# A decoder layer on one core: three projections in other iterations, one bank table, and a new order on all engines

## The chip, the cores and the metric

The kernel runs on 1 core of one Trainium2 chip. The metric is the time of one execution on the device in microseconds (us); lower is better. Times of the kernel before come from three runs and from one more execution that was profiled.

## The reference

The inputs are `x` (16 batches x 256 tokens x 256 features, float32), a context of 77 rows of 256 features for each batch, a mask, and float32 weights. The layer is computed in three steps, each on a layer norm of `x` and each added to `x`:

```python
x = x + self_attention(layernorm(x), w_Q, w_K, w_V)            # 16 heads of 16, softmax over 256 keys
x = x + cross_attention(layernorm(x), ctx, ctx, mask, ...)     # 16 heads of 16, 77 keys, with biases and Wo
x = x + ffn(layernorm(x), ...)                                 # top 1 of 8 experts, plus a shared SwiGLU, F = 704
```

The feed forward part routes each token to one of eight experts (`sigmoid` of the chosen score as a gate) and adds a shared expert.

## The kernel before, in words

The first part of the kernel is a software pipeline over the 16 batches. `over_iterations` unrolls 20 iterations; in iteration `i` each stage works on batch `i - stage`. The stages are A = 0 (load and norm of `x`, its transposes, query and key of self attention), B = 1 (self attention, context keys and values, `x1` and its norm, the cross query), C = 2 (cross attention), E = 3 (output projection, `x2`, routing, the up half of the shared expert) and D_ = 4 (the down half, writing the rows). So iterations 4 to 15 hold all stages, 0 to 3 fill the pipeline, 16 to 19 drain it. Behind the loop come 39 expert slots, which gather their tokens, run one expert and scatter the result; the change leaves them as they are.

The products are made in float16 halves: each float32 operand is a high part (made by ScalarE as a copy of the PSUM bank) and a low part (bank minus high, made by VectorE), and a projection runs the terms high x high, low x high and high x low: twelve matmuls in `project_T`. Transposes run on TensorE.

Each engine has a `body(j, i)`: a list of steps, written by hand, that fixes the engine's order. Engines meet through semaphores. Two PSUM banks serve all small products: bank M and bank A. A list per bank (`M_ORDER`, `A_ORDER`) says in what order the uses of a bank follow each other in an iteration, and `Uses.before` and `Uses.after` turn a use into a semaphore count: a use waits until all uses before it in the list have freed the bank. The score banks 0 to 3 are two pairs; `X` counts their uses. Banks 6 and 7 belong to the shared expert.

The steps of this document: `max_pair` computes two heads' scores for a row maximum that VectorE reduces; `max_T` transposes the maxima, ScalarE negates them, and SyncE's queue (SP) moves them as one more row into the stacked queries (`max_row`); `exp_pair` computes the scores again, less their maximum, and ScalarE takes the exponential; `pv_self` multiplies with the values; `heads_T` transposes the heads; VectorE divides (`x1_tile`, `attn_tile`). The stacked copies of query and key parts go through DRAM: `stack_a`, `stack_k2` and `stack_q2` write the parts and read them back in the stacked layout. In the kernel before, `a_xT`, `a_q` and `a_k` (x's transposes, query, key) stand between the exponentials of stage B, all on bank A; `q_cross` (the cross query) is the last step of TensorE in stage B's iteration, on bank M; `values` shares bank A with `attn_T` and `out_part`:

```python
for g in range(H // 2):
    on(B, max_pair, g)
    if g == 0:
        on(E, attn_T)
    if g in (2, 3):
        on(E, out_part, 2 * (g - 2))
        on(E, out_part, 2 * (g - 2) + 1)
    if g == 4:
        on(B, values)
```

Of the kernel before, what the change touches and what calls it, by code (L numbers as in the profile page):

```python
# [53 lines left out]
def frow(ft):  # L54
    return P if ft < FT - 1 else FR


A, B, C, E, D_ = range(5)
# [7 lines left out]
class Batch:  # L66
# [3 lines left out]
    def __init__(self, stage, j, i):  # L70
        self.stage, self.j, self.i = stage, j, i
        self.c = i - stage
        self.par, self.b = self.c % 2, 2 * j + self.c

# [75 lines left out]
def decoder_layer(nc, x, ctx, mask, wq, wk, wv, xq, xbq, xk, xbk, xv, xbv, xo, xbo,  # L150
                  router, w1, w3, w2, s1, s3, s2, out):
    es = ExitStack()
    with es:
# [62 lines left out]
        def weight_parts(n=D):  # L216
# [15 lines left out]
        xa, x1, x2 = part([P, 2, TT, D]), part([P, 2, TT, D]), part([P, 2, TT, D])  # L232
# [82 lines left out]
        x_in = [sem(f"x_loaded{i}") for i in range(2)]  # L315
        ln_v = [sem(f"ln{i}_variance") for i in range(3)]
        ln_r = [sem(f"ln{i}_rstd") for i in range(3)]
# [38 lines left out]
        M_ORDER = [(B, "maxT"), (C, "maxT"), (B, "O0"), (B, "O1"), (B, "T0"), (B, "T1"), (B, "xT"), (B, "q")]  # L356
        A_ORDER = [(E, "attnT"), (E, "out"), (B, "v"), (E, "xT"), (E, "route"), (A, "xT"), (A, "q"),
                   (E, "rank"), (B, "ctxT"), (A, "k"), (B, "k2"), (B, "v2"), (B, "mean"),
                   (C, "P0"), (C, "P1"), (C, "T0"), (C, "T1")]
        M_FREE, M_FULL = Uses(M_ORDER), Uses(M_ORDER, ("O0", "O1"))  # L360
        A_FREE, A_FULL = Uses(A_ORDER), Uses(A_ORDER, ("P0", "P1"))

        X = Uses([(B, f"max{n}") for n in range(4)] + [(C, f"max{n}") for n in range(2)]
                 + [(B, f"exp{n}") for n in range(4)] + [(C, f"exp{n}") for n in range(2)])
        bankA, bankM = BANKS[:, 5, :], BANKS[:, 4, :]

# [35 lines left out]
        LINKS = {A: 2, B: 9, C: 6, E: 18, D_: 1}  # L402
# [60 lines left out]
        def _(sp):  # L463

            sp.dma_start(xa[:, 0], x[0].rearrange("(t p) d -> p t d", p=P)).then_inc(x_in[0], 16)
# [13 lines left out]
            def load(q):  # L479

                plain_wait(sp, x1_done, q.n(1, -1))
                sp.dma_start(xa[:, q.par], x[q.b].rearrange("(t p) d -> p t d", p=P)).then_inc(x_in[q.par], 16)
# [18 lines left out]
            def stack_a(q):  # L501
                plain_wait(sp, a_rd, q.n(A_RD, 0))
                plain_wait(sp, a_free, A_FREE.after(q, "k"))
# [6 lines left out]
            def stack_k2(q):  # L510
                plain_wait(sp, k_rd, q.n(K_RD, 0))
                plain_wait(sp, a_free, A_FREE.after(q, "k2"))
# [13 lines left out]
            def max_row(q, dst, src, sem_):  # L526

                plain_wait(sp, m_free, M_FREE.after(q, "maxT"))
# [16 lines left out]
            def body(j, i, more=True):  # L545
# [1209 lines left out]
```

## Time and profile before

| | |
|---|---|
| median of 3 runs | 1261.5 us (1256.06 to 1261.99) |
| profiled execution: own time | 1260.32 us |
| its span, first to last instruction | 1258.5 us |
| mean granted TensorE clock | 0.943 |
| full iterations of the loop (most of them) | 52.3 us each |

The span lies inside the execution's own time; 1.8 us lie around it. Engines are PE (TensorE matmul), PEld (TensorE weight load), DVE (VectorE), ACT (ScalarE), POOL (GpSimd) and SP (SyncE, here the DMA queue). A line number is a line of the kernel before; in the order of the kernel after, of that kernel. In a timeline a row is a run of like instructions: start, duration, engine, line, operation, output from input, count, and in brackets the idle time of the engine ahead of it with what ended it. The granted clock of a stretch is a share of 2.4 GHz; the two levels are 1.2 and 2.4 GHz.

### The profile page before, as it was taken

The page shows a single profiled execution, that of the slowest core. Times are in us where ns is not written, and L with a number is a line of the kernel's source. Part 1 is how long each engine was busy: PE and PEld are TensorE (multiplying, and loading weights), DVE is VectorE, ACT ScalarE, POOL GpSimd, SP SyncE. Part 2 cuts the span into 40 slices and gives each one's busy share as a digit, 9 for nine tenths or more (in the row PEclk, how much of TensorE's full clock was granted, in tenths as well). Part 3 has the DMA queues.
Part 4 walks back from the last instruction along what each step waited for, and adds up shares of the span by engine and source line. Part 5 has one row for each costly group of instructions (what it writes and reads, how often), then busy time and mean ns, then how long its engine had stood idle before and what let it go on. Part 6 is the DMA issues. An engine that isn't in the chain of part 4 may idle for free. (4 is left out here: it accounts for less than half of the span.)

```text
span 1258.5 us, 26901 instructions
## 1 busy us (share of the span) xinstructions
PE 1038.6 (83%) x9614; PEld 667.2 (53%) x9615; DVE 788.0 (63%) x1891; ACT 494.1 (39%) x896; POOL 413.6 (33%) x520
## 2 busy tenths in 40 slices
PE   1467788878898888988889888888874889999995
PEld 1234455545555555555555555555452667777773
DVE  3643758656585865858657586675564985555552
ACT  3224263434526445253452634526321653223321
POOL 3100244242433424334243442434443233223221
PEclk9577899979999999999999999999887999999997
DMA  5121221343121131221213112120153722121110
GB/s 170 36 69 39 57 45 55 74 164 77 40 82 47 54 73 52 73 47 54 76 42 82 46 54 66 54 69 8 45 150 113 250 60 59 55 60 55 55 51 1
DMA packets 131279, 86.77 MB, mean 69 GB/s; under 512 B 43438, under 2 KB 118847, under 8 KB 131168
## 3 DMA queue, kind: packets, MB, share of 16 engines
q1 hardware_dynamic: 124912, 70.40, 20.0%
q0 software_dynamic: 6256, 14.86, 3.9%
q8 instruction: 73, 1.20, 0.5%
q14 instruction: 38, 0.31, 0.1%
HBM read 58.35 MB, written 27.51 MB: 68 GB/s over the span
## 5 line engine op out<-in xcount | busy, mean ns | idle before, releaser
L1017 ACT ACTIVATE ALL<-BANKS 128x512 f16<-128x512 f32 (+5 forms) x263 | 129.6, 506 | 259.7 <-PE BANKS L610 108.9
L1623 POOL TENSOR_TENSOR ALL<-ALL 128x2 f32<-128x2 f32 x48 | 34.6, 720 | 384.8 <-DVE ALL L1251 384.8
L1322 DVE TENSOR_REDUCE ALL<-BANKS 128x4 f32<-128x1024 f32 x128 | 151.4, 1218 | 12.1 <-PE BANKS L687 12.1
L839 PE MATMUL BANKS<-ALL 128*128 128x256 f16 (+1 forms) x1152 | 151.4, 279 | 6.4 <-DVE ALL L1439 2.7
L963 PE MATMUL BANKS<-ALL 128*128 x936 | 147.4, 314 | 1.3 <-DVE ALL L1561 1.3
L619 PE MATMUL BANKS<-ALL 128*128 128x256 f16 (+1 forms) x768 | 88.3, 269 | 59.7 <-DVE ALL L1268 23.9
L1068 ACT ACTIVATE ALL<-BANKS 128x1024 f32<-128x1024 f32 x128 | 129.3, 1028 | 20.2 <-PE BANKS L705 20.2
L839 PEld LDWEIGHTS BANKS<-ALL 128*128 128x128 f16 (+1 forms) x1152 | 106.5, 101 | 44.0 <-issue 17.3
L963 PEld LDWEIGHTS BANKS<-ALL 128*128 128x128 f16 x936 | 92.0, 98 | 47.0 <-issue 1.7
L619 PEld LDWEIGHTS BANKS<-ALL 128*128 128x128 f16 x768 | 63.2, 103 | 89.7 <-DVE ALL L1268 29.1
L1709 POOL DMA_INDIRECT out<-ALL x39 | 42.4, 1088 | 191.0 <-DVE ALL L1546 172.8
L1648 POOL CAST ALL<-ALL 128x256 f16<-128x256 f32 x96 | 42.2, 439 | 170.6 <-DVE ALL L1433 170.5
L983 PE MATMUL BANKS<-ALL 128*128 (+1 forms) x702 | 88.7, 276 | 2.4 <-DVE ALL L1554 1.8
L1076 ACT ACTIVATE ALL<-BANKS 77x1024 f32<-77x1024 f32 x64 | 65.1, 1019 | 49.3 <-PE BANKS L773 49.3
L854 PE MATMUL BANKS<-ALL 128*128 128x256 f16 (+1 forms) x576 | 79.8, 281 | 4.9 <-POOL ALL L1650 3.1
L1117 ACT ACTIVATE ALL<-BANKS 128x256 f32<-128x256 f32 x96 | 36.7, 382 | 118.9 <-PE BANKS L839 116.8
L1632 POOL TENSOR_SCALAR ALL<-ALL 128x256 f32<-128x256 f32 x64 | 78.0, 1222 | 5.0 <-POOL ALL L1623 3.0
L687 PE MATMUL BANKS<-ALL 48*128 48x256 f16 x512 | 56.8, 292 | 25.1 <-DVE ALL L1322 12.8
L983 PEld LDWEIGHTS BANKS<-ALL 128*128 128x128 f16 (+1 forms) x702 | 65.3, 98 | 19.8 <-issue 12.2
L1205 ACT ACTIVATE ALL<-BANKS 128x384 f16<-128x384 f32 (+2 forms) x117 | 35.6, 377 | 93.0 <-PE BANKS L973 93.0
L719 PE MATMUL BANKS<-ALL 128*32 128x256 f32 x1024 | 69.8, 391 | 0.6 <-ACT ALL L1068 0.4
L1286 DVE TENSOR_TENSOR ALL<-BANKS,ALL 128x512 f16<-128x512 f32 x32 | 22.1, 692 | 75.6 <-ACT ALL L1017 75.6
(175 smaller groups left out, 1813.6 us busy)
## 6 DMA issues: line engine op xcount, KB each, us to landing
ALL<-qk_parts SPq DMA_DIRECT2D x192, 64.0 KB, 2.2
ALL<-in_w SPq DMA_DIRECT2D x16, 704.0 KB, 6.8
qk_parts<-ALL SPq DMA_DIRECT2D x64, 128.0 KB
token_rows<-ALL SPq DMA_DIRECT2D x16, 512.0 KB, 2.8
ALL<-q_parts SPq DMA_DIRECT2D x96, 64.0 KB, 2.4
ALL<-in_w SPq DMA_DIRECT2D x8, 640.0 KB, 8.6
ALL<-in_x SPq DMA_DIRECT2D x16, 256.0 KB, 3.0
q_parts<-ALL SPq DMA_DIRECT2D x32, 128.0 KB, 1.9
```

The costliest lines, as they stand in the source:

```text
L619: last = mm(bank[:, g * step:g * step + width], W[w][:, k, g * P:g * P + P], xT[xp][:, k, 0:width], start=(m == k == 0), stop=(m == 2 and ...
L687: last = mm(score_banks(g)[:, k, t * S:t * S + S], Q1[64 * k:64 * k + KM, q.par, g, t * P:t * P + P], K1[64 * k:64 * k + KM, q.par, g, :], ...
L719: last = mm(bankM[32 * j:32 * j + 32, (w % 2) * S:(w % 2) * S + S], V1[:, t, h, :], P1[:, h % 8, t, :], start=(t == 0), stop=(t == TT - 1))
L839: last = mm(BANKS[0:r, 6 + k, n * S:n * S + S], (S1, S3)[n][w][:, c, f * P:f * P + r], xTp[xp][:, c, :], start=(m == c == 0), stop=(m == 2 ...
L854: last = mm(BANKS[:, 6, t * D:t * D + D], midp[xp][0:r, f, t * P:t * P + P], S2[w][0:r, f, :], start=(m == f == 0), stop=(m == 2 and f == ...
L963: last = mm(BANKS[:, bank + n, 0:FH], gTp[xp][:, q.ring % 2, k, :], experts[:, bass.ds(e + (w * EW + first + k * F + n * FH), FH)], start= ...
L983: last = mm(BANKS[:, 7, 0:D], midTp[xp][0:r, f, :], experts[0:r, bass.ds(e + (w * EW + 2 * W1 + f * D), D)], start=(f == m == 0), stop=(f ...
L1017: act.activation(dst, src, ACT.Copy, scale=scale).then_inc(sem_, 1)
L1068: act.activation(P1[:, at:at + 2].rearrange("p a t s -> p (a t s)"), score_banks(g).rearrange("p a s -> p (a s)"), ACT.Exp, scale=SCALE)\
L1076: act.activation(P2[:, at:at + 2].rearrange("p a t s -> p (a t s)"), score_banks(w, SC).rearrange("p a s -> p (a s)"), ACT.Exp, scale=SCALE)\
L1322: v.tensor_reduce(m1.rearrange("p t (k g) -> p k t g", k=2)[:, :, :, g], score_banks(g).rearrange("p k (t s) -> p k t s", t=TT), AX.X, ALU ...
L1632: ins = g.tensor_scalar(xn[n][:, t, :], src[:, q.par, t, :], mv[:, n, t, 0:1], rstd[:, n, t:t + 1], ALU.subtract, ALU.mult)
```

## The change

The change does the following. Two stages are added, X0 = -2 (load of `x`) and A0 = -1 (statistics and normalisation of `x`, load of the context), so that `x` is normalised one iteration ahead, with three buffers of `x`. `q_cross` moves from stage B to stage C, behind the first two score pairs of the next iteration. `a_xT`, `a_q` and `a_k` move to the stretch of the max reductions. The two bank lists are written anew, `q` of stage A, `v`, `ctxT`, `v2`, `mean`, `xT` and `route` are on bank M now, and the helpers `home`, `take`, `wait_full` and `wait_freed` look up in which list a product stands. The score pairs stand two and two. The order of all five engines is written anew. The addition of epsilon moves from VectorE to GpSimd. `keep_warm` adds products of the identity into bank 7 (28, 7 and 9 in iteration 1, 3 and 3 in iteration 2, 24 behind the loop), whose result nobody reads.

```diff
-A, B, C, E, D_ = range(5)
+X0, A0, A, B, C, E, D_ = range(-2, 5)
...
-        M_ORDER = [(B, "maxT"), (C, "maxT"), (B, "O0"), (B, "O1"), (B, "T0"), (B, "T1"), (B, "xT"), (B, "q")]
...
+        M_ORDER = [(C, "q"), (B, "v"), (A, "q"), (B, "maxT"), (E, "xT"), (E, "route"), (B, "ctxT"), (B, "O1"),
+                   (B, "v2"), (C, "P0"), (B, "mean"), (B, "xT")]
...
+        def home(q, name):
+
+            if (q.stage, name) in A_ORDER:
+                return bankA, a_full, a_free, A_FULL, A_FREE
+            return bankM, m_full, m_free, M_FULL, M_FREE
...
-            def body(j, i, more=True):
+            def body(j, i):
                 on = Iteration(j, i)
-                on(D_, rows)
+                on(C, stack_q2)
                 on(B, row_self)
                 on(C, row_cross)
                 on(A, stack_a)
+                on(A0, load_ctx)
+                on(D_, rows)
                 on(B, stack_k2)
-                on(B, stack_q2)
-                if more:
-                    load(Batch(A, j, i + 1))
-                    load_ctx(Batch(A, j, i + 1))
+                on(X0, load)
...
+            def keep_warm(n):
+
+                for _ in range(n):
+                    mm(BANKS[:, 7, 0:P], ident, ident, start=True, stop=True)
...
+            def take(q, name, *made):
+
+                bank, full, free, _, uses = home(q, name)
+                value = uses.before(q, name)
+                for of, use in made:
+                    _, _, other, _, others = home(of, use)
+                    if other is free:
+                        value = max(value, others.after(of, use))
+                    else:
+                        pe.wait_ge(other, others.after(of, use))
+                at_least(pe, free, value)
+                return bank, full
...
+                    keep_warm(28)
                 on(B, stacks_ready)
...
+                on(B, max_pair, 0)
+                on(B, max_pair, 1)
+                on(C, q_cross)
+                on(D_, ff_down, 0)
+                on(E, attn_T)
+                on(D_, ff_down, 1)
+                on(B, max_pair, 2)
+                on(B, max_pair, 3)
+                on(E, out_part, 0)
...
+                on(B, values)
+                on(B, max_pair, 4)
+                on(B, max_pair, 5)
+                on(A, a_xT)
+                on(D_, ff_down, 2)
+                on(D_, ff_down, 3)
+                on(B, max_pair, 6)
+                on(B, max_pair, 7)
+                on(A, a_q)
+                on(A, a_k)
                 on(C, cross_ready)
...
-                link(ins)
-                v.tensor_scalar(ve[:, n, :], mv[:, n, :, 1], EPS, None, ALU.add).then_inc(ln_v[n], 1)
+                ins.then_inc(ln_v[n], 1)
...
                 plain_wait(g, ln_v[n], q.n(1, 1))
+                g.tensor_scalar(ve[:, n, :], mv[:, n, :, 1], EPS, None, ALU.add).then_inc(ln_e[n], 1)
+                plain_wait(g, ln_e[n], q.n(1, 1))
...
-                on(A, norm, 0, xa)
-                for f in (1, 2, 3):
-                    on(E, ff_parts, f)
+                on(E, ff_parts, 1)
+                on(E, ff_parts, 2)
+                on(E, ff_parts, 3)
+                on(A0, norm, 0, xa)
                 on(E, gate_rows)
+                on(B, rstd_of, 1)
                 on(E, list_tokens)
-                on(B, rstd_of, 1)
+                on(B, bias_x1)
...
+            norm(Batch(A0, 0, -1), 0, xa)
             over_iterations(g, body)
```

Where the rows moved, first place: TensorE in a full iteration, x's transposes and the query product. Before, L610 are the transposes (128x128), L705 the score pairs of the exponentials, and L619 the query product:

```order
L610 MATMUL BANKS<-ALL 128x128 [waits a_bank_free,ln0_normed]
L610 MATMUL BANKS<-ALL 128x128 x3
L705 MATMUL BANKS<-ALL 128x256 [waits score_banks0_free]
L705 MATMUL BANKS<-ALL 128x256 x3
L619 MATMUL BANKS<-ALL 128x256 [waits self_weights_split,a_bank_free]
L619 MATMUL BANKS<-ALL 128x256 x11
```

In the change L638 are the transposes, L888 the down projection, L721 the score pairs of the maxima, and L647 the query and then the key product:

```order
L638 MATMUL BANKS<-ALL 128x128 [waits a_bank_free,ln0_normed]
L638 MATMUL BANKS<-ALL 128x128 x3
L888 MATMUL BANKS<-ALL 128x256 x18
L721 MATMUL BANKS<-ALL 128x256 [waits score_banks0_free]
L721 MATMUL BANKS<-ALL 128x256 x3
L721 MATMUL BANKS<-ALL 128x256 [waits score_banks1_free]
L721 MATMUL BANKS<-ALL 128x256 x3
L647 MATMUL BANKS<-ALL 128x256 [waits self_weights_split,m_bank_free,a_bank_free]
L647 MATMUL BANKS<-ALL 128x256 x11
L647 MATMUL BANKS<-ALL 128x256 [waits self_weights_split,a_bank_free]
L647 MATMUL BANKS<-ALL 128x256 x11
```

One score pair stood between the transposes and the query product, and now 18 matmuls and two pairs do; the key product, which stood a block of other work later, follows at once.

Second place: TensorE where one iteration ends and the next begins. Before, L610 are the transposes of x1, L729 those of the heads, L619 the cross query, L687 the first score pair:

```order
L610 MATMUL BANKS<-ALL 128x128 [waits m_bank_free,ln1_normed]
L610 MATMUL BANKS<-ALL 128x128 x3
L729 MATMUL BANKS<-ALL 128x128 [waits a_bank_free]
L729 MATMUL BANKS<-ALL 128x128 x3
L619 MATMUL BANKS<-ALL 128x256 [waits m_bank_free]
L619 MATMUL BANKS<-ALL 128x256 x11
L687 MATMUL BANKS<-ALL 128x256 [waits score_banks0_free,a_stacks_built]
```

In the change the same are L638, L765, L647 and L721, and L872 is the last up block of the shared expert:

```order
L638 MATMUL BANKS<-ALL 128x128 [waits m_bank_free,ln1_normed]
L638 MATMUL BANKS<-ALL 128x128 x3
L872 MATMUL BANKS<-ALL 64x256 [waits ff_bank1_free]
L872 MATMUL BANKS<-ALL 64x256 x11
L765 MATMUL BANKS<-ALL 128x128 [waits a_bank_free]
L765 MATMUL BANKS<-ALL 128x128 x3
L721 MATMUL BANKS<-ALL 128x256 [waits score_banks0_free,a_stacks_built]
L721 MATMUL BANKS<-ALL 128x256 x3
L721 MATMUL BANKS<-ALL 128x256 [waits score_banks1_free]
L721 MATMUL BANKS<-ALL 128x256 x3
L647 MATMUL BANKS<-ALL 128x256 [waits m_bank_free]
L647 MATMUL BANKS<-ALL 128x256 x11
```

The cross query moved behind two score pairs of the next iteration, and an up block moved between x1's transposes and it.

Third place: SP's queue in the sixth iteration, which loads two experts' weights (`in_w`). Before, the cross query's parts (`q_parts`) and the loads of the next `x` and context stand ahead of the weights, and the rows of the tokens (L542) and the maximum rows (L530) behind them:

```order
L490 DMA q_parts<-ALL 128x2x256 [waits cross_queries_split,c_stacks_built]
L490 DMA q_parts<-ALL 128x2x256
L498 DMA ALL<-q_parts 16x8x256 [waits c_parts_written]
L498 DMA ALL<-q_parts 16x8x256 x5
L482 DMA ALL<-in_x 128x2x256 [waits x1_done]
L486 DMA ALL<-in_ctx 77x256 [waits mask_done]
L487 DMA ALL<-in_mask 128x2x77
L423 DMA ALL<-in_w 128x2x704 x2
```

In the change the cross query's parts (L513, L521) stand behind the weights (L443, L449) and ahead of the maximum rows (L553):

```order
L443 DMA ALL<-in_w 128x2x704 x2
L443 DMA ALL<-in_w 128x5x256
L449 DMA ALL<-in_w 64x256
L513 DMA q_parts<-ALL 128x2x256 [waits cross_queries_split,c_stacks_built]
L513 DMA q_parts<-ALL 128x2x256
L521 DMA ALL<-q_parts 16x8x256 [waits c_parts_written]
L521 DMA ALL<-q_parts 16x8x256 x5
L553 DMA ALL<-ALL 1x8x256 [waits m_bank_free]
L553 DMA ALL<-ALL 1x8x256
```

The cross query's transfers moved from the end of one iteration's list to the head of the next one's, and with it from ahead of the weights to behind them.

## Rows read from the trace of the kernel before

**Rows 1.** The page's first section: busy time, share of the span, instructions

```profile
PE 1038.6 (83%) x9614; PEld 667.2 (53%) x9615; DVE 788.0 (63%) x1891; ACT 494.1 (39%) x896; POOL 413.6 (33%) x520
```

**Rows 2.** Busy time by stretches: iterations 1, 2, 5, 8 and 16

```profile
core 0: us, PE busy (x) PEld busy (x) DVE busy (x) ACT busy (x) POOL busy (x), PEclk, DMA share, GB/s
...
37.70:85.50 47.80, 28.17 (x218) 14.63 (x218) 21.53 (x44) 13.11 (x21) 5.13 (x5) 0.68 0.14 37
85.50:136.70 51.20, 39.37 (x331) 20.00 (x330) 26.42 (x54) 20.26 (x32) 6.27 (x6) 0.70 0.20 52
...
241.50:304.05 62.55, 49.74 (x480) 30.24 (x479) 36.34 (x96) 23.60 (x41) 19.84 (x26) 0.89 0.39 120
...
408.70:461.02 52.32, 45.91 (x480) 28.78 (x479) 36.23 (x95) 23.26 (x41) 19.80 (x26) 1.00 0.23 60
...
829.70:877.30 47.60, 42.41 (x452) 26.33 (x451) 33.43 (x88) 21.54 (x38) 16.79 (x23) 1.00 0.12 31
```

**Rows 3.** Waits of TensorE in 408.70 to 461.02: total us, times, longest

```profile
PE BANKS L628 <- DVE ALL L1372: 1.3, 1, 1.3
PE BANKS L619 <- DVE ALL L1268: 1.3, 1, 1.3
PE BANKS L619 <- DVE ALL L1280: 1.2, 1, 1.2
PE BANKS L619 <- DVE ALL L1272: 0.9, 1, 0.9
```

**Rows 4.** Timeline of TensorE: x's transposes in a full iteration

```profile
431.99 0.66 PE L610 MATMUL BANKS<-ALL 128*128 128x128 f32 x4
```

**Rows 5.** TensorE by line, 408.70 to 461.02: down projection, max score pairs

```profile
L854 PE MATMUL BANKS<-ALL 128*128 128x256 f16 (+1 forms) x36 | 4.8, 274 | 0.0
...
L687 PE MATMUL BANKS<-ALL 48*128 48x256 f16 x32 | 3.5, 274 | 0.3 <-DVE ALL L1322 0.3
```

**Rows 6.** VectorE by line, 408.70 to 461.02: the max reductions

```profile
L1322 DVE TENSOR_REDUCE ALL<-BANKS 128x4 f32<-128x1024 f32 x8 | 9.5, 1219 | 0.2 <-PE BANKS L687 0.2
```

**Rows 7.** Timeline of VectorE: second attention tile, first and last; an expert's subtraction

```profile
407.17 0.25 DVE L1332 RECIPROCAL ALL<-BANKS 128x16 f32<-128x16 f32 x1
...
408.70 0.15 DVE L1367 COPY ALL<-ALL 128x1 f32<-128x1 f32 x1
...
919.09 5.08 DVE L457 TENSOR_TENSOR ALL<-ALL 128x1408 f16<-128x1408 f32 x4
```

**Rows 8.** Timeline of TensorE, drain: cross query, and first use of its stack

```profile
875.90 1.48 PE L619 MATMUL BANKS<-ALL 128*128 128x256 f16 x12 [0.91 <-DVE ALL L1272]
...
887.70 0.44 PE L752 MATMUL BANKS<-ALL 128*128 128x308 bf16 x2 [2.70 <-DMA ALL<-q_parts]
```

**Rows 9.** Timeline of SP's queue: self stack of a full iteration, written and read

```profile
443.87 1.95 SPq L490 DMA_DIRECT2D qk_parts<-ALL  x4
450.75 6.24 SPq L498 DMA_DIRECT2D ALL<-qk_parts  x12
```

**Rows 10.** Timeline of TensorE at five places

```profile
37.72 1.04 PE L687 MATMUL BANKS<-ALL 48*128 48x256 f16 x8 [12.24 <-DMA ALL<-qk_parts]
...
54.28 1.03 PE L705 MATMUL BANKS<-ALL 49*128 49x256 f16 x8 [3.07 <-DMA ALL<-ALL]
...
269.23 0.61 PE L705 MATMUL BANKS<-ALL 49*128 49x256 f16 x4 [6.53 <-DMA ALL<-ALL]
...
447.84 0.70 PE L680 MATMUL BANKS<-ALL 77*128 77x256 f32 x2
...
966.88 0.66 PE L956 MATMUL BANKS<-ALL 128*128 128x128 f32 x2 [11.78 <-DMA ALL<-token_rows,ALL]
```

**Rows 11.** Timeline of GpSimd: tables ready, the bias addition, a slow cast

```profile
16.23 0.10 POOL L1613 MEMSET ALL<- 128x1 f32 x1
...
458.23 1.45 POOL L1639 TENSOR_TENSOR ALL<-ALL 128x512 f32<-128x512 f32 x1
...
919.24 4.66 POOL L1648 CAST ALL<-ALL 64x256 f16<-64x256 f32 x1 [3.08 <-DVE ALL L1433]
```

More of the change, by code:

```diff
@@ L73, in __init__ @@
         self.par, self.b = self.c % 2, 2 * j + self.c
+        self.ring, self.loads = self.c % 3, 16 * (self.c // 3 + 1)
     def n(self, per, more):
@@ L678, in ctx_mean @@
             def ctx_mean(q):
-                a_use(q, "mean")
-                mm(split(bankA[:, 0:D], H), mean77, V2[:, q.par, :, 0:HD], start=True, stop=True).then_inc(a_full, 1)
+                bank, full = take(q, "mean", (q, "v2"))
+                mm(split(bank[:, 0:D], H), mean77, V2[:, q.par, :, 0:HD], start=True, stop=True).then_inc(full, 1)
             def max_pair(q, g):
-                at_least(pe, s_free[g % 2], X.before(q, f"max{g // 2}"))
+                at_least(pe, s_free[g % 2], X[g % 2].before(q, f"max{g // 2}"))
@@ L693, in max_T @@
                 for banks in range(2):
-                    pe.wait_ge(s_free[banks], X.after(q, last_use))
-                m_use(q, "maxT")
+                    pe.wait_ge(s_free[banks], X[banks].after(q, last_use))
+                bank, full = take(q, "maxT")
                 for t in range(TT):
-                    last = pe.transpose(bankM[0:H, t * P:t * P + P], m[:, t, :], ident)
-                last.then_inc(m_full, 1)
+                    last = pe.transpose(bank[0:H, t * P:t * P + P], m[:, t, :], ident)
+                last.then_inc(full, 1)
             def exp_pair(q, g):
-                at_least(pe, s_free[g % 2], X.before(q, f"exp{g // 2}"))
+                at_least(pe, s_free[g % 2], X[g % 2].before(q, f"exp{g // 2}"))
                 for t in range(TT):
@@ L723, in heads_T @@
             def heads_T(q, t):
-                use, bank, full = (a_use, bankA, a_full) if q.stage == C else (m_use, bankM, m_full)
-                src = OT if q.stage == B else OT2
-                use(q, f"T{t}")
+                src, last_use = (OT, "O1") if q.stage == B else (OT2, "P1")
+                bank, full = take(q, f"T{t}", (q, last_use))
                 for w in range(4):
@@ L1326, in normalise @@
             def normalise(q, t, link, scale=None):
-                bank, full, free, nfull, nfree = ((bankA, a_full, a_free, A_FULL, A_FREE) if q.stage == C
-                                                  else (bankM, m_full, m_free, M_FULL, M_FREE))
-                v.wait_ge(full, nfull.after(q, f"T{t}"))
+                bank, free = wait_full(v, q, f"T{t}")
                 heads = split(bank, H)
```

482 lines of the change are left out of this document (245 added, 237 removed).

## The prediction

> **What bounds the kernel now.** I read four views in this order. The page's first section comes first [rows 1]: TensorE is busy 83% of the span and no other engine is above 63%, so TensorE is the one to look at, but 17% of 1258.5 us (about 220 us) is not matmul. The busy time by stretches shows where that lies [rows 2]. In a full iteration of the batch loop, 408.70 to 461.02, TensorE works 45.91 of 52.32 us at a granted clock of 1.00 and is idle for 6.41 us; VectorE works 36.23, ScalarE 23.26, GpSimd 19.80. The two iterations that fill the pipeline (37.7 to 136.7) are different: TensorE works 28.17 of 47.8 and 39.37 of 51.2 us, at a mean clock of 0.68 and 0.70 between the two levels, 1.2 and 2.4 GHz. So there are two kinds of loss: 6.4 us in each full iteration, and 19.6 + 11.8 = 31.4 us of idle time, much of the rest at half clock, in the two filling ones.
>
> Third, the waits of TensorE in that full iteration [rows 3] say what the 6.4 us are. The four longest, 1.3 + 1.3 + 1.2 + 0.9 = 4.7 us, all stand ahead of a projection (values, query, key, cross query), and all end with a VectorE instruction that frees a bank or writes the low half of the input: L1372 is the sum x2, L1268 the low half of x, L1280 the low half of the context, L1272 the low half of x1. The other six, at most 0.4 us each, make up the rest. Fourth, order of time: the transposes of x take 0.66 us [rows 4], then one score pair runs, then the query product waits 1.3 us for the chain transposes, ScalarE copy, VectorE subtraction, although nothing else in the program needs that product so early. TensorE is thus bound by its own order: its program puts too little between a producer and its user.
>
> **The change part by part.** *Query and key products* go to the stretch of the max reductions. Between the transposes of x and the query product there now lie 18 matmuls of the down projection, half of 4.8 us, and two score pairs of 0.4 us [rows 5]: 3.2 us, where the chain needs the 1.3 us wait plus one pair, about 1.7 us, and up to one reduction of VectorE in front of it, 9.5 / 8 = 1.2 us [rows 6]. It fits by 0.3 us. The key product stands directly behind the query product on the other bank, so the 1.2 us go. *Cross query* goes behind the first two score pairs of the next iteration; the last block of the up projection, four transposes and the two pairs (0.9 us) cover its chain, so the 0.9 us go. *Values* now takes the bank that the cross query held, which ScalarE has long emptied: 1.3 us go. *The small waits* (1.7 us) are partly removed, since the two score pairs stand together and the down projection's sum leaves its bank earlier; I leave 0.5 us per iteration for new small waits (the cross heads' last copy on ScalarE, the rank bank). So a full iteration goes from 52.3 to 46.4, 5.9 us less, with bounds of 3 (half of it comes back) and 6.4 (all gone).
>
> *Does another engine become the bound?* VectorE needs 36.2 of 46.4 us. At the seam of two iterations it finishes the second attention tile, 408.85 - 407.17 = 1.7 us [rows 7], after TensorE's last transposes, so its reductions start late; its 9.5 us and the copies between them then end about when TensorE reaches the transposes of the maxima (estimate: 15 us against 16). *The moved epsilon addition* (a VectorE instruction of 0.2 us) becomes one on GpSimd with a wait more; it delays three normalisations by some 0.3 us. I cost it at nothing: the self normalisation is now needed an iteration later, the others have as much TensorE work ahead. If that cover is gone, x3's transposes come 0.3 us late, 4 us in all.
>
> *The cross query's DMA chain* is the one place where the change shortens a distance. Product end to its stacked copy took 887.70 - (875.90 + 1.48) = 10.3 us where TensorE had to wait for it [rows 8]. It now starts after two pairs and the product, 0.9 + 1.5 = 2.4 us into the iteration, and is ready at 12.7. Until the cross scores TensorE has eight pairs, 36 down matmuls and four projections of 1.48 to do, 3.5 + 4.8 + 5.9 = 14.2 us without the output projection and transposes. At least 1.5 us are left, so I cost it at nothing. On the DMA queue that transfer now leads the iteration; what stood there before it (the self stack, 443.87 to 456.99 [rows 9]) now comes behind it and the two row transfers, and still has half an iteration. *The maximum row* needed 3.1 us from transposes to first use in the filling iteration [rows 10]; now two cross blocks, x3's transposes, an up block and the router stand there. *The expert weights* loaded in the sixth iteration held that row for 6.5 us [rows 10] and cost 62.55 - 52.32 = 10.2 us with the half clock behind it; now they stand ahead of the cross query's transfers instead. I take the same 10.2 us; bounds 0 and 16.
>
> *The filling iterations.* Of their 31.4 idle us I take half, 16 us: the query and key products leave the chain between the maximum row and the next iteration, where both had TensorE waiting, but the first of the two stays paced by eight reductions. Against it: GpSimd makes its tables only after a normalisation that has moved ahead of them. They were ready at 16.3 us [rows 11], far ahead of the first scores at 37.7 [rows 10]; now they come some 15 to 18 us later, and the 28 warming matmuls wait for them. One costs between a transpose (0.66 / 4 = 0.17) and half a 256-column float product (0.35) [rows 4, 10], twice that at half clock: 28 are 5 to 20 us. I take 8, of which about 2 delay the first scores and are in the 16. Bounds for the whole filling: a loss of 5 and a gain of 31.
>
> *The drain.* The iteration from 829.7 has 5.2 us idle and no query or key product; I take 3. The last warming group (24) stands in an idle stretch of 11.8 us [rows 10] and I count nothing either way. The 39 expert slots behind it are unchanged.
>
> Sum: 13 iterations (the fourth to the sixteenth) x 5.9 = 76.7, filling 16, drain 3: 95.7 us. The profiled execution took 1260.3 us, 1.2 us under the median of 1261.5 of the runs shown. 1260.3 - 95.7 = 1164.6; I say **1165 us**.
>
> **A rule that speaks against it.** VectorE and GpSimd do hold each other up in this trace: a GpSimd cast of 64x256 took 4.66 us beside VectorE's expert subtraction of 5.08 [rows 7, 11]. The Trainium skill, SBUF — State Buffer, Who interferes with whom, says that a VectorE instruction with two SBUF inputs and a GpSimd instruction that reads SBUF share a port pair as an exclusive lock, the later one blocking fully. By that rule the sum would be the second rival's below.
>
> **The rivals.** *Part of the waits comes back* elsewhere: ScalarE has its exponentials, four copies and the tanh steps close together now, and every 0.3 us by which one is late stops TensorE. For it: the cover of the query product is only 0.3 us. Against it: VectorE and ScalarE have 10 and 23 us to spare. Half the gain is 13 x 2.9 = 38 us less: 1203, or 1190 where a third stays.
>
> *GpSimd holds VectorE at the seam.* The bias addition (1.45 us [rows 11]) now runs beside the attention tiles, whose last step has two SBUF inputs. One such hold per iteration puts VectorE's reductions 1.45 us late; about 1 us of slack is there and 0.5 to 1 us remains: 13 x 0.8 = 10 us, 1175.
>
> *Slower: the cross query's stack comes late.* The queue issues its transfers in the order written. If it reaches that transfer late by one self stack, 13.1 us [rows 9], the cross scores start at 25.8 instead of some 15.5 (estimate: the 14.2 above and the rest), so each iteration waits about 10 us and takes 56.4; 13 x 4.1 = 53 us lost against 19 gained: 1294. It decides against the change from a wait of 5.9 + 19 / 13 = 7.4 us per iteration, a transfer about 10 us late. Against it: the x load that now stands ahead of it waits for x1, which is made some 6 us before the iteration ends. *The change doesn't do what it says:* the products land on other banks but the same instructions free them, the full iterations stay at 52.3, and only filling and drain gain: 1241.
>
> **How the numbers follow.** Chances: the forecast (1146 to 1183) 0.64, part comes back 0.17, the hold at the seam 0.08, no effect in full iterations 0.04, a late stack 0.07, of which 0.03 ends near no change. The range is **1146 to 1203**: the low end is 6.4 us in 13 iterations (83), 31 in filling less what the warming takes (27), drain 4; the high end is the first rival at half. Faster by over 0.5% (about 6 us, about what a measurement of this kernel can tell from no change): 0.64 + 0.17 + 0.08 + 0.04 = 0.93; same 0.03; slower 0.04.
>
> **What would show it.** Right: full iterations of 46 to 47 us with TensorE busy 45.9, no wait over 0.5 us ahead of the four projections, the fourth iteration starting near 121 us instead of 136.7. Wrong: a wait of TensorE on the cross query's transfer in each full iteration, a wait on the maximum row or on ScalarE's exponentials above 1 us, a first score later than 43 us, or VectorE busy without a gap through the reductions.

## The result, and the profile after

The changed kernel takes 1139.9 us (median of 4 runs, 1138.1 to 1142.8), the kernel before 1258.9 beside it: a ratio of 0.9056 [0.9021, 0.9092]. The forecast of 1165 had the direction, but the time lies below the low end of its range, 1146. The profiled execution took 1138.6 us, 1.3 under the median; its span is 1136.7 against 1258.5, 121.8 us less.

The first section of the page after, to be read beside [rows 1]:

```profile
PE 1001.6 (88%) x9762; PEld 698.8 (61%) x9763; DVE 808.9 (71%) x1843; ACT 491.3 (43%) x896; POOL 428.0 (38%) x568
```

TensorE is busy 88% of the span, but its busy time also fell, by 37 us, with 148 matmul records more (the warming). Where the span went is told by the marks of one instruction per iteration, the copy that ends VectorE's second attention tile (L1367 before, L1408 after):

| stretch | before | after | gain |
|---|---|---|---|
| start to the fourth iteration | 135.5 | 118.3 | 17.2 |
| fourth and fifth iteration | 106.0 | 90.4 | 15.6 |
| sixth (expert weights) | 62.5 | 59.0 | 3.5 |
| seventh to sixteenth | 525.7 | 448.2 | 77.5 |
| seventeenth | 47.6 | 46.1 | 1.5 |
| eighteenth to the end | 381.2 | 374.7 | 6.5 |

So 96.6 us come from the 13 full iterations. Busy time by stretches after (the sixth iteration, a full one, the eighteenth; columns as in [rows 2]):

```profile
208.68:267.72 59.04, 45.70 (x482) 30.91 (x479) 37.88 (x92) 23.11 (x42) 20.98 (x29) 0.88 0.48 127
402.16:446.98 44.82, 43.12 (x482) 30.02 (x479) 37.80 (x93) 23.12 (x42) 20.97 (x29) 1.00 0.29 69
...
762.01:798.38 36.37, 27.14 (x266) 18.30 (x263) 23.16 (x57) 16.64 (x26) 19.04 (x22) 0.95 0.24 78
```

A full iteration takes 44.82 us instead of 52.32. TensorE's idle time falls from 6.41 to 1.70 us, which is 4.7 of the 7.5; the other 2.8 are its *busy* time, 43.12 instead of 45.91 for the same products at the same granted clock of 1.00. These are all the waits of TensorE left in that iteration, against [rows 3]:

```profile
PE BANKS L647 <- DVE ALL L1312: 0.8, 1, 0.8
PE BANKS L721 <- DVE ALL L1365: 0.3, 1, 0.3
PE BANKS L647 <- DVE ALL L1307: 0.2, 1, 0.2
PE BANKS L832 <- DVE ALL L1317: 0.2, 1, 0.2
```

The waits ahead of values and key are gone, the query's is 0.2 of 1.3; the cross query still waits 0.8 of 0.9 for the low half of x1 (L1312). VectorE's timeline at the seam, the place where two iterations meet, says why that half is late:

```profile
441.45 0.42 DVE L1376 TENSOR_TENSOR ALL<-BANKS,ALL 128x256 f32<-128x256 f32 x1
441.92 2.05 DVE L1405 SCALAR_TENSOR_TENSOR ALL<-ALL 128x256 f32<-128x256 f32 x1
444.00 0.69 DVE L1312 TENSOR_TENSOR ALL<-BANKS,ALL 128x512 f16<-128x512 f32 x1
...
446.44 0.50 DVE L1405 SCALAR_TENSOR_TENSOR ALL<-ALL 128x256 f32<-128x256 f32 x1
```

The last step of the first attention tile takes 2.05 us, the same step of the second 0.50. GpSimd's timeline there:

```profile
441.39 0.98 POOL L1719 DMA_INDIRECT token_list<-ALL  x1 [0.30 <-issue]
442.39 1.29 POOL L1686 TENSOR_TENSOR ALL<-ALL 128x512 f32<-128x512 f32 x1
```

The bias addition (L1686) ends at 443.68, the long step at 443.97. The same picture stands in every iteration from the fourth to the seventeenth: 2.04 to 2.23 us for the first step, 0.50 for the second. In the kernel before, the two also met, with the addition 0.19 us behind the step, and there it was the addition that grew, to 1.45 us [rows 11]; without such a neighbour it took 1.26:

```profile
458.04 0.51 DVE L1364 SCALAR_TENSOR_TENSOR ALL<-ALL 128x256 f32<-128x256 f32 x1
...
130.98 1.26 POOL L1639 TENSOR_TENSOR ALL<-ALL 128x512 f32<-128x512 f32 x1 [0.85 <-DVE ALL L1351]
```

### The profile page after: what moved, and what is told of

The parts are those of the page before. It is cut to its first block and busy times, and to the rows that moved or that the text cites. A ratio compares the mean times of both kernels' runs of the same rounds, so it can differ in the third digit from the quotient of the medians.

```text
span 1136.7 us, 27274 instructions
## 1 busy us (share of the span) xinstructions
PE 1001.6 (88%) x9762; PEld 698.8 (61%) x9763; DVE 808.9 (71%) x1843; ACT 491.3 (43%) x896; POOL 428.0 (38%) x568
## 5 line engine op out<-in xcount | busy, mean ns | idle before, releaser
L872 PE MATMUL BANKS<-ALL 128*128 128x256 f16 (+1 forms) x1152 | 145.6, 277 | 3.3 <-DVE ALL L1474 2.4
L1111 ACT ACTIVATE ALL<-BANKS 128x1024 f32<-128x1024 f32 x128 | 123.5, 1017 | 23.4 <-PE BANKS L739 23.4
L872 PEld LDWEIGHTS BANKS<-ALL 128*128 128x128 f16 (+1 forms) x1152 | 108.6, 101 | 30.5 <-issue 15.4
L1667 POOL TENSOR_SCALAR ALL<-ALL 128x2 f32<-128x2 f32 x48 | 11.4, 238 | 236.4 <-DVE ALL L1288 236.4
L647 PE MATMUL BANKS<-ALL 128*128 128x256 f16 (+1 forms) x768 | 79.9, 259 | 21.4 <-DVE ALL L1312 13.5
L647 PEld LDWEIGHTS BANKS<-ALL 128*128 128x128 f16 x768 | 62.1, 100 | 43.8 <-DVE ALL L1312 18.0
L1119 ACT ACTIVATE ALL<-BANKS 77x1024 f32<-77x1024 f32 x64 | 65.3, 1021 | 43.4 <-PE BANKS L819 25.4
L888 PE MATMUL BANKS<-ALL 128*128 128x256 f16 (+1 forms) x576 | 77.7, 281 | 5.9 <-POOL ALL L1697 3.2
L1027 PEld LDWEIGHTS BANKS<-ALL 128*128 128x128 f16 (+1 forms) x702 | 64.5, 97 | 19.2 <-issue 12.1
L1471 DVE SCALAR_TENSOR_TENSOR ALL<-ALL,BANKS 128x256 f32<-128x256 f32 x96 | 39.9, 416 | 46.3 <-ACT ALL L1155 46.3
L888 PEld LDWEIGHTS BANKS<-ALL 128*128 128x128 f16 (+1 forms) x576 | 54.9, 100 | 21.3 <-issue 8.4
L1697 POOL TENSOR_TENSOR ALL<-ALL 128x256 f16<-128x256 f32 x96 | 64.6, 673 | 7.8
```

Source lines behind the costliest of these rows:

```text
L647: last = mm(bank[:, g * step:g * step + width], W[w][:, k, g * P:g * P + P], xT[xp][:, k, 0:width], start=(m == k == 0), stop=(m == 2 and ...
L872: last = mm(BANKS[0:r, 6 + k, n * S:n * S + S], (S1, S3)[n][w][:, c, f * P:f * P + r], xTp[xp][:, c, :], start=(m == c == 0), stop=(m == 2 ...
L888: last = mm(BANKS[:, 6, t * D:t * D + D], midp[xp][0:r, f, t * P:t * P + P], S2[w][0:r, f, :], start=(m == f == 0), stop=(m == 2 and f == ...
L1027: last = mm(BANKS[:, 7, 0:D], midTp[xp][0:r, f, :], experts[0:r, bass.ds(e + (w * EW + 2 * W1 + f * D), D)], start=(f == m == 0), stop=(f ...
L1111: act.activation(P1[:, at:at + 2].rearrange("p a t s -> p (a t s)"), score_banks(g).rearrange("p a s -> p (a s)"), ACT.Exp, scale=SCALE)\
L1119: act.activation(P2[:, at:at + 2].rearrange("p a t s -> p (a t s)"), score_banks(w, SC).rearrange("p a s -> p (a s)"), ACT.Exp, scale=SCALE)\
```

## The experiments

All ratios are to the kernel before, measured beside each run. Differences in us between other kernels are of medians; some runs were made on other chips, and the kernel before had medians of 1258.9 to 1260.8 beside them. Lines and iteration times are of one profiled execution each.

**1. Does grouping take busy time from TensorE? The double pairs taken apart.**

```diff
-on(B, max_pair, 2); on(B, max_pair, 3); on(E, out_part, 0); on(E, out_part, 1)
+on(B, max_pair, 2); on(E, out_part, 0); on(E, out_part, 1); on(B, max_pair, 3)
...
-on(B, exp_pair, 0); on(B, exp_pair, 1); on(E, ff_up, 1)
+on(B, exp_pair, 0); on(E, ff_up, 1, (0,)); on(B, exp_pair, 1); on(E, ff_up, 1, (1,))
```

> The changed kernel with six of its eight double score pairs taken apart again (a maxima pair, 128-row matmuls, a maxima pair; the same for the exponentials), same work, same banks. Theory S (each change between 48- or 49-row and 128-row matmuls costs TensorE time of its own; by the timelines 0.33 us for a lone pair against 0.27 in a double one, and 0.09 us on the group in front): TensorE's busy time in a full iteration rises from 43.1 by 6 x 0.15 = 0.9 us to about 44.0, the iteration from 44.8 to about 45.7, the kernel by some 12 to 14 us. Theory W (the busy time fell only because there are fewer waits, each of which leaves the tail of the last matmul, about 0.16 us, counted as busy): busy stays at 43.1 apart from 0.16 for each new wait, and with no new wait the time stays within 3 us.

1158.1 us, 0.9208 [0.9169, 0.9247], 18 us slower than the changed kernel, more than the 12 to 14 expected. In the profile 12 us lie in the 13 full iterations, 1.2 in each of the ten behind the sixth, and the fourth starts 4.6 us later (more on that at the end). A full iteration:

```profile
410.40:456.40 46.00, 44.12 (x481) 29.25 (x479) 37.94 (x92) 23.33 (x42) 20.93 (x29) 1.00 0.26 66
```

Busy time rises by 1.00 us, as theory S has it (each change of shape costs TensorE time), though only two waits are left, which by theory W (only the number of waits sets the busy time) would have lowered it. Two rows of the timeline show part of the price in the changed kernel: twelve matmuls last 1.32 us from start to start when like ones follow, and 1.41 when a score pair does:

```profile
405.23 1.48 PE L832 MATMUL BANKS<-ALL 128*128 128x256 f16 x12 [0.20 <-DVE ALL L1317]
406.55 1.47 PE L656 MATMUL BANKS<-ALL 128*128 128x256 f16 x12
407.96 0.61 PE L721 MATMUL BANKS<-ALL 48*128 48x256 f16 x8
```

The Trainium skill, TensorEngine Tiling (Array Packing), Key Properties, says that changing the tiling mode drains TensorE. In the program the products of a score pair take 48 rows from partition 0 or 64; that going over to them from 128-row products is such a change is argued, not shown. The rows show 0.09 us there.

**2. The grouping alone, in the kernel before.**

```diff
-for g in range(H // 2): on(B, max_pair, g) ...
+on(B, max_pair, 0); on(B, max_pair, 1); on(E, attn_T); ...
-on(B, exp_pair, 0); on(E, ff_up, 3); on(B, exp_pair, 1)
+on(B, exp_pair, 0); on(B, exp_pair, 1); on(E, ff_up, 3)
```

> The kernel before with one thing of the change alone: its score pairs put two and two (eight lone maxima pairs to four doubles, six lone exponential pairs to three more doubles); banks, projections, cross query and all other engines' orders stay. Taking six doubles apart in the changed kernel cost 1.0 us of TensorE's busy time. By the theory that each change of shape costs TensorE time (theory S): seven joined here take 7 x 0.17 = 1.2 us from the busy time of 45.91, to about 44.7; one pair more also lies between two producers and their users, so the waits fall by up to 0.6 us; the iteration goes from 52.3 to 50.5 to 51.1, the kernel gains 15 to 24 us. By the theory that only the number of waits sets the busy time (theory W): busy stays within 0.3 us of 45.9 with the same number of waits, and the gain is at most 0.6 us an iteration, 8 us. If VectorE's reductions, which now come two at a time, set the pace: new waits on them, and no gain.

1256.9 us (10 runs), 0.9993 [0.9977, 1.0009]: nothing. The third case of the expectation came. A full iteration, and its longest waits:

```profile
410.00:462.60 52.60, 45.42 (x480) 29.24 (x479) 36.11 (x95) 23.30 (x41) 19.79 (x26) 1.00 0.23 60
```

```profile
PE BANKS L687 <- DVE ALL L1327: 2.2, 2, 1.6
PE BANKS L619 <- DVE ALL L1277: 0.9, 1, 0.9
PE BANKS L619 <- DVE ALL L1273: 0.8, 1, 0.8
PE BANKS L619 <- DVE ALL L1285: 0.6, 1, 0.6
```

Busy time falls by 0.5 us although there are 13 waits instead of 10; query, key and cross query wait 1.1 us less, and values another 1.1. But the scores now wait 2.2 us for VectorE's reductions, 1.9 more than before. Here grouping did not pay, because the other work between the doubles did not give VectorE its time.

**3. The cover of the query product taken away.**

```diff
 on(A, a_xT)
+on(A, a_q)
 on(D_, ff_down, 2); on(D_, ff_down, 3); on(B, max_pair, 6); on(B, max_pair, 7)
-on(A, a_q)
 on(A, a_k)
```

> The changed kernel with one step moved: the query product directly behind the transposes of x, no other work between them; banks, the order of all other engines and the DMA queue stay. By the prediction's chain (ScalarE's copy and VectorE's subtraction, with up to one reduction in front of it) the product then waits 1.3 to 2.5 us for the low half of x, the wait leaves 0.15 us of tail counted as busy, and standing apart from the key product costs 0.1 to 0.2: the full iteration goes from 44.8 to some 46.2 to 47.2, the kernel loses 18 to 31 us. If another engine's work or the DMA queue sets the pace of the full iteration and the order of the products does not: the wait appears but another one goes, and the iteration stays within 0.5 us of 44.8.

1198.5 us, 0.9541 [0.949, 0.9593], 59 us slower, twice the upper end of what was expected. In the profile 51 us lie in the 13 full iterations. Two neighbouring full iterations, and the longest waits of the first of them:

```profile
377.10:427.30 50.20, 44.98 (x481) 30.83 (x479) 37.90 (x92) 23.03 (x42) 20.94 (x29) 0.97 0.27 66
...
427.30:475.90 48.60, 43.38 (x481) 30.01 (x479) 37.91 (x93) 23.10 (x42) 20.95 (x29) 1.00 0.26 64
```

```profile
PE BANKS L647 <- DVE ALL L1307: 2.7, 1, 2.7
PE BANKS L731 <- DVE ALL L1329: 1.0, 1, 1.0
```

The product waits 2.7 us, since VectorE does two reductions before the low half of x; the reductions behind are held up with it, and the transposes of the maxima wait 1.0 more. About every second iteration also runs at a granted clock of 0.97 instead of 1.00 and is busy 1.6 us longer, though both have the same waits: in the first of these two the half level comes right behind the product that waited. The changed kernel has no such fall in these iterations, so here the wait cost more than its length.

**4. The cross query one block later.**

```diff
-on(C, q_cross); on(D_, ff_down, 0)
+on(D_, ff_down, 0); on(C, q_cross)
```

> The changed kernel with the cross query product moved behind the first quarter of the down projection (one more block of 1 us between its input and it). The product waits 0.85 us for the low half of x1 in each full iteration of the changed kernel. If the wait is only a matter of too little cover: it goes, the full iteration falls from 44.8 to about 44.0 (by theory W another 0.16 us of busy time goes with it, to 43.8), some 10 to 14 us in all. If the stack of the cross query then comes late for the cross scores, or VectorE's reductions become the limit at the seam (their second pair is waited for anyway): a new wait of 0.5 us or more takes its place and the time stays within 3 us.

1162.5 us, 0.9228 [0.919, 0.9266], 23 us slower. The new wait of the expectation's second case came, but the time did not stay within its 3 us: in the profile 11 us are lost in the 13 full iterations, 5 in filling and 5 in the eighteenth. The wait changed its place and grew, and the one ahead of the output projection (L832) grew from 0.2 to 0.9:

```profile
PE BANKS L888 <- issue: 1.6, 1, 1.6
PE BANKS L832 <- DVE ALL L1317: 0.9, 1, 0.9
PE BANKS L647 <- DVE ALL L1307: 0.2, 1, 0.2
```

The first quarter of the down projection (L888) needs the last two up blocks freed, and VectorE frees the last one (L1474) behind the held step, which takes 2.05 us here too: its instruction ends at 408.18, TensorE goes on at 408.29. The profile names no releaser for it; the program's wait and the two times do.

```profile
407.77 0.41 DVE L1474 SCALAR_TENSOR_TENSOR ALL<-ALL,BANKS 64x256 f32<-64x256 f32 x1
...
408.29 1.14 PE L888 MATMUL BANKS<-ALL 128*128 128x256 f16 x9 [1.66 <-issue]
```

So the seam is bound by VectorE, not by the cover of one product, which leads to the next run.

**5. GpSimd's bias addition moved out of the seam.**

```diff
 on(C, q_cross)
+on(C, bias_x1)
 ...
-on(B, bias_x1)
```

> The changed kernel with GpSimd's bias addition to x1 moved from the seam into the next iteration, behind the cross query's subtraction (its result is read an iteration later still). In the changed kernel the last step of the first attention tile takes 2.05 us on VectorE while that addition of 1.29 us runs on GpSimd, 0.50 for the second tile; the low half of x1 stands behind it and the cross query waits 0.85 us for that half. If the addition holds VectorE: the step takes 0.5 to 1.0 us, the wait of 0.85 goes, the full iteration falls from 44.82 to about 43.9 to 44.0, the kernel by 10 to 13 us. If the hold is of the indirect transfers or of the cast that now follow each other there: the step still takes 1.5 us or more and the time stays within 3 us. If the step is long for a reason of VectorE's own: 2.05 us stays.

1133.9 us, 0.899 [0.8963, 0.9018], 6 us faster than the changed kernel, where 10 to 13 were expected. The step and what follows it on VectorE, and the full iteration behind them:

```profile
399.80 0.48 DVE L1405 SCALAR_TENSOR_TENSOR ALL<-ALL 128x256 f32<-128x256 f32 x1
400.31 0.69 DVE L1312 TENSOR_TENSOR ALL<-BANKS,ALL 128x512 f16<-128x512 f32 x1
```

```profile
403.50:446.90 43.40, 42.84 (x482) 30.06 (x480) 36.30 (x93) 22.95 (x42) 20.75 (x29) 1.00 0.33 74
```

2.05 becomes 0.48 us, the wait ahead of the cross query is gone, and with it the 0.3 ahead of the second double pair. The indirect transfer still runs beside the step (399.26 to 400.24) and the cast still follows it, so neither held it. The iteration loses 1.4 us, idle time 1.14 and busy time 0.28: with two waits fewer, 0.14 us for each, near theory W's tail of 0.16. In this profile the kernel gives some of it back in the start (122.5 instead of 118.3), the sixth iteration (60.4) and the eighteenth (40.2).

**6. The indirect transfers of the token list moved too.**

```diff
 on(C, q_cross)
+on(C, bias_x1); on(D_, list_tokens)
 ...
-on(E, list_tokens); on(B, bias_x1)
```

> As before, and the two indirect transfers of the token list (1.1 and 1.0 us on GpSimd) moved as well, to the head of the next iteration behind the bias addition. If the bias addition alone holds VectorE: nothing beyond the run without them, within 2 us. If the indirect transfer, which runs when that step starts, holds it too: the step falls from what that run shows to 0.5 us, the seam gains up to 0.5 us more in each full iteration, up to 6 us in all. If the transfers come too late for the list or GpSimd's normalisation of x2 behind them does for the transposes of x3: a wait of TensorE on that normalisation appears, up to 2 us an iteration, and the kernel is slower by as much as 25 us.

1188.2 us, 0.9435 [0.9401, 0.947]: 54 us slower than run 5, and not for a reason that the expectation named. TensorE waits 1.3 to 4.0 us for the cross query's stack in each of the nine full iterations from 270 to 706. What the DMA issues took to land, in 418 to 436 of this run (columns: issues, KB each, median us to landing):

```profile
ALL<-q_parts SPq DMA_DIRECT2D x6, 64.0 KB, 6.9
...
token_list<-ALL POOLq DMA_INDIRECT x2, 8.0
```

and in 402 to 422 of the changed kernel:

```profile
ALL<-q_parts SPq DMA_DIRECT2D x6, 64.0 KB, 2.3
```

Beside the two indirect transfers the stack takes 6.9 us instead of 2.3 (2.4 in run 5, which differs from this one by those transfers alone). This is the slower rival's end, a late stack, by another door.

**7. Query and key back among the exponentials.** The bank lists and the steps of ScalarE and VectorE follow this order.

```diff
-on(A, a_xT) ... on(A, a_q); on(A, a_k); on(C, cross_ready)
+on(C, cross_ready)
...
+on(A, a_xT); on(B, exp_pair, 2); on(B, exp_pair, 3); on(A, a_q)
...
+on(A, a_k)
```

> The changed kernel with the transposes of x and the query and key products back among the exponentials, about where the kernel before has them (banks and the other engines' steps in the order that this asks for); cross query, values and the double pairs stay. If the waits ahead of the two products were the main part of the gain: two waits of about 1.3 us each come back on VectorE's low half of x and of the context or on a bank, the full iteration goes from 44.8 to some 47.5, the self stack then comes late for the next iteration, and the kernel loses 35 us or more. If another part of the change (double pairs, values, cross query) carries it: waits of less than 0.5 us, an iteration under 45.6, a loss of under 12 us.

1310.8 us, 1.0404 [1.0369, 1.0439]: slower than the kernel before. In a full iteration of 57.7 us, the three longest waits:

```profile
PE BANKS L787 <- DMA ALL<-q_parts: 6.3, 1, 6.3
PE BANKS L647 <- DVE ALL L1307: 1.7, 1, 1.7
PE BANKS L647 <- DVE ALL L1329: 1.5, 1, 1.5
```

The two product waits are back, 3.2 us; the larger loss is the wait on the queue, 6.3 us. The queue is issued in the order written, the self stack now comes behind the rows only at 466.9, the context's stack and x behind that, and the next cross query's stack behind all of them. The undo therefore has two parts, and in this order of the queue the cross query at the head of the iteration worked only with query and key early.

**8. The expert weights one transfer at a time.**

```diff
-if i == 5: load_expert(sp, 0); load_expert(sp, 1)
...
 on(B, stack_k2)
+if 5 <= i < 13: load_expert(sp, (i - 5) // 4, ((i - 5) % 4,))
```

> The changed kernel with the eight transfers of the first two experts' weights issued one in each of eight iterations, behind the context stack, instead of all at the head of the sixth iteration. If it is their bulk in front of the cross query's stack that makes the sixth iteration 59.0 us instead of 44.8: that iteration falls to about 45, each of the eight loses at most 0.5 us, and the kernel gains 10 to 14 us. If a single transfer of 0.7 MB is already in the way of the self stack or the cross query's stack: up to six iterations get a wait on the stack of 2 us or more, and the gain is gone.

1133.0 us, 0.8998 [0.8963, 0.9033], 7 us faster, where 10 to 14 were expected; its interval overlaps the changed kernel's a little, and the iteration times decide. The sixth falls from 59.0 to 44.8, so the bulk ahead of the cross query's stack was its cost. The seventh takes 48.4, with 1.9 us of wait on that stack, more than the 0.5 allowed for; two others take 45.5. The fourth iteration starts 4.9 us later in this profile.

**9 and 10. The same behind the cross query's stack, with the bias addition moved: one transfer at a time, and all at once.**

```diff
 on(C, stack_q2)
+if 5 <= i < 13: load_expert(sp, (i - 5) // 4, ((i - 5) % 4,))
 on(B, row_self)
```

All at once, the line that is added there is `if i == 5: load_expert(sp, 0); load_expert(sp, 1)`. Both have the edit of run 5 too.

> The changed kernel with GpSimd's bias addition an iteration later and the eight transfers of the first two experts' weights issued one in each of eight iterations, this time behind the cross query's stack and ahead of the maximum rows. The stack of the cross query lands about 10 us into the iteration and the rows are written 14 us into it: if a transfer of 0.7 MB goes through in that gap, no iteration shows a wait on the cross query's stack or on the row above 0.5 us, the sixth falls from 59 to 43.5 and the kernel takes 1118 to 1123 us. If the transfer holds the row: a wait of 1 to 5 us on it in six iterations, and the kernel stays at 1125 to 1140.

> As the run with the bias addition an iteration later, with the eight transfers at once in the sixth iteration, but behind the cross query's stack. If the place in the queue is what costs (the cross query's stack waits behind 4.3 MB): that wait of about 12 us goes and a wait of the exponentials on the maximum row of 6 us or more takes its place, as in the kernel before [its sixth iteration 62.55 against 52.3]; the sixth iteration is 50 to 58 and the kernel gains 2 to 8 us over 1134. If the bulk costs the same wherever it stands: within 2 us of 1134.

One at a time: **1113.2 us, 0.8826 [0.8786, 0.8866]**, the fastest kernel here, 2.3% under the changed one and 5 us under the expected range; every iteration from the fourth to the sixteenth takes 43.4 to 43.9. All at once: 1124.9 us (5 runs, 1114.4 to 1125.2), 0.8928 [0.8904, 0.8952], 9 us under run 5 where 2 to 8 were expected. Its profile is of the 1114.4 us execution; the sixth iteration takes 54.1 there, with the waits expected for it:

```profile
PE BANKS L739 <- DMA ALL<-ALL: 7.6, 1, 7.6
PE BANKS L787 <- DMA ALL<-q_parts: 1.3, 1, 1.3
```

So behind the stack the bulk still costs 10.6 us of that iteration, against 14.2 ahead of it.

**11 and 12. Without the warming matmuls of filling, and without the last 24.** Both leave out products that no result uses.

```diff
-keep_warm(28), keep_warm(7), keep_warm(9), keep_warm(3), keep_warm(3)
```

```diff
-keep_warm(24)
```

> The changed kernel without the warming matmuls of the second and third iterations (28, 7, 9, 3 and 3); the last group of 24 ahead of the expert slots stays. If the warming gives the clock that the changed kernel shows in filling (0.96 in the third iteration against 0.70 before): filling loses most of what the change gained there, 10 to 18 us, with a granted clock near 0.7 in it. If filling gained by the order of the products alone: the first score pair starts 8 us earlier, and the time is the same or up to 6 us less.

> The changed kernel without the 24 warming matmuls ahead of the expert slots (the other warming groups stay). The prediction counted them at nothing. By that: within 2 us. If they bring the granted clock of the first slots up: 3 to 8 us slower, with a lower granted clock in the first slots.

Without the first five groups 1144.4 us, 0.9094 [0.9058, 0.9129]: 4.5 us slower, with overlapping intervals, and between the two cases expected. The first score pair comes at 36.96 instead of 41.70, the fourth iteration starts at 119.7 instead of 118.3. The third iteration's clock is 0.85 against 0.96, not 0.70 as before, so by these two profiles filling gained mostly by the order of the products: 15.8 of its 17.2 us are there without the warming. Without the last group 1147.2 us, 0.9101 [0.9069, 0.9134], 7 us slower; again the intervals overlap. Of that 5 us stand in filling, which this edit doesn't touch. The expert slots take 289.7 us instead of 286.4, the first 30 us of them at 0.95 instead of 1.00; but run 5, with that group, also shows 289.8 at 0.94. What the last group is worth stays open, between nothing and 3 us.

## Why the prediction missed

**The step that failed** is the term of the full iterations: "5.9 us less, with bounds of 3 (half of it comes back) and 6.4 (all gone)". It took TensorE's busy time of 45.91 us as a floor and its idle 6.41 us as all there was to gain. The iterations gained 7.5 us each, and 96.6 instead of 76.7 in 13. The idle part, 4.7, was smaller than forecast; 2.8 us came from the busy time, a gain that the sum had at nothing. Two causes of it can be estimated from the runs. A wait leaves 0.14 us of the last matmuls' tail counted as busy (run 5), and ten waits became four: 0.8 us. A double taken apart costs 0.21 us (run 1: 1.00, and 0.28 for two waits fewer, over six doubles), or 0.13 (run 2: 0.49, and 0.42 for three waits more, over seven), and the change joins seven: 0.9 to 1.5 us. By line, the busy time of the maxima's pairs falls from 3.5 us [rows 5] to 3.2, of the exponentials' from 3.0 (before, L705) to 2.4, and of the cross values from 2.6 (before, L783) to 2.1. After:

```profile
L721 PE MATMUL BANKS<-ALL 48*128 48x256 f16 x32 | 3.2, 272 | 0.3 <-DVE ALL L1365 0.3
...
L739 PE MATMUL BANKS<-ALL 49*128 49x256 f16 x32 | 2.4, 272 | 0.0
...
L819 PE MATMUL BANKS<-ALL 77*32 77x256 f32 x32 | 2.1, 385 | 0.0
```

The rest, 0.5 to 1.1 us, would lie in the cross values and the products that now stand two and two; no run took those apart.

Point by point:

- *Query, key, values:* the mechanism held. The cover of the query had 0.3 us to spare by the prediction and leaves a wait of 0.2; without it the wait is 2.7 (run 3).
- *Cross query:* missed. "so the 0.9 us go": 0.8 stayed, because VectorE's step in front of the low half of x1 was held by GpSimd. That is the second rival, given 0.08. Its mechanism is there in each full iteration, 1.55 us long, priced at 0.8 and worth 1.4 (run 5). It did not make the kernel slower than the forecast because the busy time gave more. The Trainium skill, SBUF — State Buffer, Who interferes with whom, states an exclusive lock, by which the later of the two blocks fully. The trace agrees that they exclude each other, with 2.05 us beside the addition and 0.48 without; but by the recorded starts the step came first (441.92 against 442.39) and was held all the same, so which of two will be held can't be told from these starts.
- *Cross query's DMA chain at nothing:* right for full iterations, none of which waits for it. Runs 6 and 7 show how thin the margin is: there it costs 1.3 to 6.3 us in the iterations read and, in run 7 with the product waits, the whole gain. The rival that ends slower was one order of the queue away.
- *Expert weights:* the size was off. The excess of the sixth iteration is 59.0 - 44.8 = 14.2 us, not 10.2, inside its bounds of 0 and 16; the stack waits 11.7 us there.
- *Filling 16:* 17.2, which two profiles that may differ by 5 us there can't confirm closely. The 28 warming matmuls took 8.4 us, as taken, but delayed the first scores by 4.7 us (41.70 against 36.96 in run 11), not by 2; they still came before 43.
- *Drain 3:* 8.0. The seventeenth iteration gains 1.5, the eighteenth 4.6 (41.0 to 36.4) and the expert slots 3.3, and the stretch between loses 1.4. The slots vary as much between kernels that have the same ones.
- *The epsilon addition at nothing:* not tried alone; no wait of a full iteration ends with a normalisation.

## What to carry to other kernels

TensorE's busy time was no floor here: joining matmuls of one shape and removing waits lowered it too. So bound a gain by idle time *plus* 0.1 to 0.2 us, as measured here, for each shape change and each wait that goes. Ask of every wait what holds its producer before adding cover in front of it: here one block more made the kernel slower, and moving an addition of another engine, whose result was needed an iteration later, made the wait vanish. Put bulk loads in the gap of the queue where the next urgent transfer is furthest away, one at a time; that and the addition took another 2.3% from this kernel.

## What was not expected of the hardware

- A GpSimd addition of 1.29 us between SBUF tiles stretched VectorE's step with two SBUF inputs from 0.48 to 2.05 us, where in the kernel before the step had stretched the addition by 0.19; the indirect transfer's issue on GpSimd just ahead of it, which runs beside the same step in run 5, did not.
- Two indirect transfers of a token list slowed six direct ones of 64 KB from 2.3 to 6.9 us to landing.
- With a wait of 2.7 us in each iteration the granted clock fell in about every second one, 1.6 us of busy time each (run 3).
- Filling varies by 5 us between kernels that are alike there. In the changed kernel the values product ran at the full level, in run 4 at the half one:

```profile
44.88 1.48 PE L656 MATMUL BANKS<-ALL 128*128 128x256 f16 x12
```

```profile
45.54 2.74 PE L656 MATMUL BANKS<-ALL 128*128 128x256 f16 x12
```

Their fourth iterations start at 118.3 and 123.7; in the other kernels whose filling is the same it is 117.2 and 117.6 in two and 122.5 to 123.4 in six. Differences of 5 us between two single profiles of this kernel are therefore no result.
